# Squares in buffers of their own, the stretch between two loops moved into the first loop's block, and the maximum's matmuls over six units

**Profiler page.** How to read it: one execution, slowest core, us unless ns; L and a number is a source line. 1 busy time by engine, 2 the same in 40 slices (tenths; PEclk the granted TensorE clock), 3 DMA queues, 4 the chain that set the end, 5 groups by cost and what they waited for, 6 DMA issues and landing times. The chain is left out here.

```text
span 2576.8 us, 50024 instructions
## 1 busy us (share of the span) xinstructions
PE 2415.6 (94%) x14783; PEld 1220.9 (47%) x14783; DVE 1667.3 (65%) x2278; ACT 1431.4 (56%) x2074; POOL 1322.7 (51%) x1258
## 2 busy tenths in 40 slices
PE   5799999999999996889999999999999999999979
PEld 3244444444444442455555555455555555555544
DVE  4365566655656655677667677677676676776746
ACT  3355555555555551377467377376475574673742
POOL 2245555555555562148268177185383482681761
PEclk8799999999999997999999999999999999999979
DMA  4678888888888884055235144154253351451520
GB/s 111 204 210 240 238 242 238 240 244 233 243 233 233 234 227 141 1 139 139 62 101 140 32 127 122 40 135 101 60 137 72 90 138 49 112 140 28 135 58 33
DMA packets 398198, 367.31 MB, mean 143 GB/s; under 512 B 248930, under 2 KB 284338, under 8 KB 398146
## 3 DMA queue, kind: packets, MB, share of 16 engines
q1 hardware_dynamic: 365474, 252.87, 39.0%
q0 software_dynamic: 32672, 113.79, 13.6%
HBM read 178.86 MB, written 81.79 MB: 101 GB/s over the span
## 5 line engine op out<-in xcount | busy, mean ns | idle before, releaser
L1519 PE MATMUL bank<-xT_hi,w_pair 128*128 128x512 f16 x2048 | 630.7, 379 | 2.0 <-DVE conv L1884 2.0
L2103 POOL TENSOR_TENSOR g_t<-acum_slot,cb_diag 128x512 f32<-128x512 f32 x256 | 368.2, 1460 | 332.6 <-ACT acum_slot L1726 332.6
L948 ACT ACTIVATE probs<-bank 128x512 f32<-128x512 f32 x512 | 304.9, 597 | 359.2 <-PE bank L866 354.4
L1884 DVE SCALAR_TENSOR_TENSOR conv<-bank,chan,conv 128x510 f32<-128x510 f32 (+2 forms) x480 | 350.9, 744 | 113.0 <-ACT conv L1697 86.3
L1519 PE MATMUL bank<-xT_lo,w_pair 128*128 128x512 f16 x1024 | 388.1, 379 | 0.0
L1000 DVE TENSOR_REDUCE neg_max<-bank 128x2 f32<-128x512 f32 x512 | 324.4, 685 | 92.7 <-PE bank L846 92.3
L1519 PEld LDWEIGHTS bank<-xT_hi,w_pair 128*128 128x128 f16 x2048 | 201.0, 98 | 238.5 <-issue 9.4
L1657 PE MATMUL bank<-wout,gated_h 128*128 128x512 f16 x1024 | 306.0, 381 | 3.2 <-DVE gated_l L2081 2.5
L986 DVE SCALAR_TENSOR_TENSOR q_l<-bank,q_h 128x512 f16<-128x512 f32 x128 | 87.8, 686 | 197.5 <-ACT q_h L921 197.5
L2113 POOL TENSOR_TENSOR gated<-y,gate 128x512 f32 (+1 forms) x128 | 162.6, 1271 | 101.1 <-DVE y L1927 97.1
L2121 POOL TENSOR_TENSOR sq_sum<-sq_sum,y 128x512 f32<-128x512 f32 x128 | 196.5, 1535 | 32.4 <-ACT y L1736 22.4
(11 more groups left out here) (214 smaller groups left out, 4118.1 us busy)
## 6 DMA issues: line engine op xcount, KB each, us to landing
acum_slot<-acum_rows SPq DMA_DIRECT2D x128, 512.0 KB, 3.8
pair_raw<-_L_attn_b_in_proj_w_dram POOLq DMA_DIRECT2D x64, 512.0 KB, 5.8
pair_cut<-w_pair POOLq DMA_DIRECT2D x64, 512.0 KB, 3.6
rope_raw<-in_L_attn_a_Wq_rope_dram SPq DMA_DIRECT2D x64, 256.0 KB, 5.5
out_raw<-L_attn_b_out_proj_w_dram POOLq DMA_DIRECT2D x64, 256.0 KB, 6.6
q_b<-q_h SPq DMA_DIRECT2D x128, 128.0 KB, 2.3
q_a<-q_h SPq DMA_DIRECT2D x128, 128.0 KB, 2.4
q_a<-q_l SPq DMA_DIRECT2D x128, 128.0 KB, 2.6
```

The costliest lines, as they stand in the source:

```text
L948: nc.scalar.activation(probs[u][:, :, :].rearrange("p e q -> p (e q)"), st_bank[u % 2][:, :], ACT.Exp, scale=EXP_SCALE).then_inc(exp_done, 1)
L1519: last = nc.tensor.matmul(proj_bank(r, z, h)[:, :], x, w_, start=i == 0, stop=i == len(passes) - 1)
L1884: nc.vector.scalar_tensor_tensor(acc[:, :, back:], src[:, :, 0:256 - back], chan[:, ds(t0, 1), 3 - back], acc[:, :, back:], ALU.mult, ALU. ...
L2103: nc.gpsimd.tensor_tensor(g_t[u][:, :], acum_k[k][:, e, h * HALF:(h + 1) * HALF], cb_diag[:, 4 * h:4 * h + 4, :].rearrange("p t l -> p (t ...
```

**Timings so far.**

- median of 3 runs: 2574.85 us (2570.17 to 2576.22)
- profiled execution: 2578.36 us, its span 2576.8 us
- PE busy: 2415.6 us, 94%
- DVE, ACT, POOL busy: 65%, 56%, 51%
- granted TensorE clock, 980 to 1000 us, then 1000 to 1020 us: 0.50, 0.93
- DMA share, 200 to 980 us: 0.84 to 0.85

**Task.**

```
x = x + attention(layernorm(x))       # 128 heads; content 4 + rope 64 wide; rows of 128 queries
    scores = (q_c k_c + q_r k_r) / sqrt(68); out = softmax(scores) v; out @ Wo
x = x + ffn(layernorm(x))             # x @ (W + lora).T + bias
x = x + state_space(layernorm(x))     # 128 heads x 64, 8 groups, chunks of 128
    hBC = silu(conv4(proj)); Y = Y_diag + Y_off + hs * D
    g = Y * silu(gate); var = mean(g*g) over each group; g * rsqrt(var + eps) * norm_w; @ out_proj
x = x + ffn(layernorm(x))
```

**Modification.** Four things change. The square is written to `sq[h]` and no longer to `y[h]`; `skip` waits for the gate and not for the sum of squares, and ScalarE's square waits for the sum of the step before. `between` has no block and no buffers of its own: its parts for each engine are called at the end of the attention block's parts, its tiles are views of `vals`, and its halves `parts` are the `rope` tiles. The early load comes in step 58 instead of 62, the first 96 rows of `total` are inverted in VectorE's last step, and the last 32 rows are loaded as 128 x 256 (`late`), inverted in one instruction and spread by four matmuls of 256 columns. The eight combinations for the maximum lie in units 2 to 7 instead of 4 to 7.

```diff
+    EARLY = PAIRS - 6
...
+    def load_late(sp, sums):
+        for h in range(2):
+            for b in range(2):
+                at = 32 * (2 * h + b)
+                sp.dma_start(sums[at:at + 32, :], stored[96:P, b, 4, h]).then_inc(late_landed, 16)
+        for b in range(2):
+            sp.dma_start(mixed[:, DC - 1, :].rearrange("p (h b q) -> p h b q", h=2, b=2)[:, :, b, :],
+                         stored[96:P, b, 0:4]).then_inc(late_landed, 16)
...
+        rest = between(nc, m, rope, vals[:, :, :, :].rearrange("p t h v -> p (t h v)"), wo, wo_landed, mixed, total,
+                       out_landed, early_landed, late_landed, load_late, vslot_ready)
...
-                    if isinstance(pr, int) and pr == PAIRS - 2:
+                    if isinstance(pr, int) and pr == EARLY:
                         for j in range(2):
-                            sp.wait_ge(out_landed[j], 31 * 16 + 1)
+                            sp.wait_ge(out_landed[j], EARLY // 2 * 16 - 15)
                         load_mixed(sp, range(DC - 1), slice(0, 96), early_landed)
...
                 store(PAIRS - 1, PAIRS - 1)
+                rest.sync(sp)
...
                 walk(pool, step)
+                rest.gpsimd(pool)
...
-                        if u >= 4 and has(pr + 2):
-                            scores_for_max(pr + 2, k + 2, 2 * u - 8)
-                            scores_for_max(pr + 2, k + 2, 2 * u - 7)
+                        if has(pr + 2):
+                            for n in ((), (), (0,), (1,), (2,), (3,), (4, 5), (6, 7))[u]:
+                                scores_for_max(pr + 2, k + 2, n)
...
                 values(PAIRS - 1, PAIRS - 1, 1)
+                pe.wait_ge(q_lo, PAIRS * 2)
+                pe.wait_ge(max_done, PAIRS * 8)
+                pe.wait_ge(neg_out, PAIRS)
+                rest.tensor(pe, st_taken=(exp_done, PAIRS * 8), ot_taken=(ot_out, PAIRS))
...
+                    if isinstance(pr, int) and pr == PAIRS - 1:
+                        dve.wait_ge(vslot_ready, PAIRS)
+                        rest.invert_early(dve)
                     low_pair(pr, k)
...
+            def spread_late(h):
+                pe.wait_ge(mixed_done, h + 3)
+                for b in range(2):
+                    rows = slice(64 * h + 32 * b, 64 * h + 32 * b + 32)
+                    last = nc.tensor.matmul(spread_bank[2 + h][:, b * QUARTER:(b + 1) * QUARTER],
+                                            spread_w[:, rows, :].rearrange("p h v -> p (h v)"), late,
+                                            start=True, stop=True)
+                last.then_inc(spread, 1)
...
+            dve.wait_ge(late_landed, 16 * 6)
+            nc.vector.reciprocal(late[:, :], late[:, :]).then_inc(inverted_late, 1)
...
+    sq = [sb(f"squares{h}", [P, HALF]) for h in range(2)]
...
             def square(g, j, h):
                 act.wait_ge(gate_done, (g * GP + j) * 2 + h + 1 + CREDIT)
+                act.wait_ge(sq_done, (g * GP + j) * 2 - 2 + h + 1 + CREDIT)
                 alone(act, m.held)
-                nc.scalar.activation(y[h][:, :], gated[:, ds(j, 1), h * HALF:(h + 1) * HALF]
+                nc.scalar.activation(sq[h][:, :], gated[:, ds(j, 1), h * HALF:(h + 1) * HALF]
...
                 dve.wait_ge(y_ready, n * 4 + 2 * h + 2 + CREDIT)
-                dve.wait_ge(sq_done, n * 2 - 2 + h + 1 + CREDIT)
+                dve.wait_ge(gate_done, n * 2 - 2 + h + 1 + CREDIT)
...
-                nc.gpsimd.tensor_tensor(sq_sum[:, cols], sq_sum[:, cols], y[h][:, :], ALU.add).then_inc(sq_done, 1)
+                nc.gpsimd.tensor_tensor(sq_sum[:, cols], sq_sum[:, cols], sq[h][:, :], ALU.add).then_inc(sq_done, 1)
```

More of the change, by code:

```diff
@@ L587, in attention @@
     early_landed, late_landed = sem("mix_early_landed"), sem("mix_late_landed")
+    stored = out_rows.rearrange("n (e b v) (h q) -> (n e) b v h q", e=2, b=2, h=2)
+    def load_late(sp, sums):
[6 more added lines that the diff above has]
+                         stored[96:P, b, 0:4]).then_inc(late_landed, 16)
     def load_mixed(sp, groups, rows, landed):
-        stored = out_rows.rearrange("n (e b v) (h q) -> (n e) b v h q", e=2, b=2, h=2)
         for b in range(2):
@@ L972, in _ @@
                 take_outputs(PAIRS - 1, PAIRS - 1)
+                rest.scalar(act)
             @block.vector
@@ new lines, in _, with between, view, sem @@
+                rest.vector(dve)
+def between(nc, m, parts, place, wo, wo_landed, mixed, total, out_landed, early_landed, late_landed, load_late, vslot_ready):
+    used = [0]
+    def view(columns):
+        used[0] += columns
+        return place[:, used[0] - columns:used[0]]
+    def sem(n):
+        return m.sem("bt_" + n)
+    spread_w = view(4 * P).rearrange("p (h v) -> p h v", v=4)
+    stats = [view(TT * 6).rearrange("p (t x) -> p t x", t=TT) for s in range(2)]
+    moments = [view(TT * 2).rearrange("p (t x) -> p t x", t=TT) for s in range(2)]
+    rstd = [view(TT) for s in range(2)]
+    tile_n = [[view(D) for k in range(2)] for s in range(2)]
+    late = view(TOK // 4)
+    spread_set = sem("spread_set")
+    inverted_late, spread, mixed_done = (sem(n) for n in ("inverted_late", "spread", "mixed"))
+    rows_turned, chan_set = sem("rows_turned"), sem("chan_set")
+    (stats_done, moments_done, sd_done, rstd_done, recip_done, normed, turned, hi_done, lo_done, product, added,
+     biased) = m.stage_sems
+    was = dict(m.stage_counts)
+    for s in m.stage_sems:
+        m.stage_counts[s] += {recip_done: 4, biased: TT}.get(s, 2 * TT)
+    LAG = 2
+    def nth(signal, s, t):
+        before = min(t + 1, TT) + max(0, t - LAG) if s == 0 else min(t + LAG + 1, TT) + t + 1
+        return was[signal] + before
+    wo_bank, ffn_bank = (m.bank[5], m.bank[6]), (m.bank[7], m.bank[2])
+    turn_bank = ((m.bank[3], m.bank[4]), (m.bank[0], m.bank[1]))
+    spread_bank = (*ffn_bank, *turn_bank[1])
+    rows_bank = turn_bank[0][0]
+    QUARTER = TOK // 4
+    class Rest:
+        @staticmethod
+        def sync(sp):
+            sp.wait_ge(vslot_ready, PAIRS)
+            for k in range(2):
+                sp.wait_ge(out_landed[k], 32 * 16 + 1)
+            load_late(sp, late)
+            for k in range(2):
+                sp.wait_ge(m.cut_stored[k], 16 * PAIRS)
+            sp.wait_ge(m.bc_stored, 16 * (2 * GROUPS + 1))
+            sp.wait_ge(m.rows_landed, 16 * 5)
+            sp.dma_start(m.dt_w[:, :, :], m.bc_cut[2 * GROUPS], transpose=True).then_inc(m.rows_landed, 16)
+            turn_bc(m, sp, 0)
+            for n in range(2):
+                turn_pair(m, sp, n, n)
+            for p in range(2):
+                sp.dma_start(m.weff_kept[p], m.weff[p][:, :, :]).then_inc(m.weff_moved, 16)
+            sp.wait_ge(m.weff_moved, 32)
+        @staticmethod
+        def gpsimd(pool):
+            for t in range(TT):
+                pool.wait_ge(normed, nth(normed, 0, t))
+                nc.gpsimd.tensor_tensor(m.x[:, t, :], m.x[:, t, :], m.bias[:, :], ALU.add).then_inc(biased, 1)
+        @staticmethod
+        def tensor(pe, st_taken, ot_taken):
+            def turn_rows():
+                pe.wait_ge(m.rows_landed, 16 * 5)
+                pe.wait_ge(m.halves_set, 3)
+                conv = m.conv_rows[:, :].rearrange("t (p k) -> t k p", k=4)
+                for k in range(4):
+                    nc.tensor.transpose(rows_bank[:, k * NT:(k + 1) * NT], conv[:, k, :],
+                                        m.ident[0:NT, 0:NT])
+                nc.tensor.transpose(rows_bank[:, 4 * NT:5 * NT], m.bias_rows[:, :], m.ident[0:NT, 0:NT])
+                nc.tensor.matmul(rows_bank[:, 5 * NT:5 * NT + PAIRS], m.halves[:, :], m.skip_rows[:, :],
+                                 start=True, stop=True).then_inc(rows_turned, 1)
+            def spread_group(n, rows):
+                g, h = n // 2, n % 2
+                if n >= 4:
+                    pe.wait_ge(mixed_done, n - 3)
+                nc.tensor.matmul(spread_bank[n % 4][:, :],
+                                 spread_w[rows, 32 * g:32 * g + 32, :].rearrange("p h v -> p (h v)"),
+                                 total[rows, h * HALF:(h + 1) * HALF], start=True, stop=True).then_inc(spread, 1)
+            def spread_late(h):
[6 more added lines that the diff above has]
+                last.then_inc(spread, 1)
+            def out_product(t, groups):
+                if t >= 2:
+                    pe.wait_ge(added, nth(added, 0, t - 2))
+                for g in groups:
+                    last = nc.tensor.matmul(wo_bank[t % 2][:, :], mixed[:, g, t * P:(t + 1) * P], wo[:, g, :],
+                                            start=g == 0, stop=g == DC - 1)
+                if g == DC - 1:
+                    last.then_inc(product, 1)
+            def turn(s, t):
+                pe.wait_ge(normed, nth(normed, s, t))
+                if t >= 2:
+                    pe.wait_ge(lo_done, nth(lo_done, s, t - 2))
+                for c_ in range(DC):
```

(153 more changed lines are left out.)

232 lines of the change are left out of this document (removed).

**Forecast.** Where the change acts, TensorE was taken to set the pace, so only its idle time counted. 2574.85 - 17 (between the loops) - 18 (state space) - 8 (maxima) = 2531.9; stated as 2531 us, range 2508 to 2553.

**After the run.** The kernel now needs 1.7% less time.

The changed kernel takes 2527.49 us (median of 4 runs, 2524.63 to 2531.17) against 2573.21 us for the kernel before on the same chip. The ratio is 0.9826, with a 95% interval of 0.9809 to 0.9844: 45 us less, 40 to 49 by the interval. The profiled execution took 2524.63 us.

A forecast was written before the change was run, and what follows sets the result against it.

The forecast's parts named there:

- the stretch between the loops: Between attention and state space: TensorE idle time and slow matmuls come back, less the early load's charge; -17 us in sum.
- the state space: Skip sum waits for the gate only, no longer for GpSimd's previous squares (23.4 us in 44 TensorE waits); gain 18 us.
- spreading the maximum's matmuls over six units: Attention's loop: looks like 0.7 us x 62 pairs = 43 us, but put near 0.1 us a pair, 8 us.
- the early load's cost: Attention's loop: the early load falls into a step that still moves queries; charged 2 us.
- 16.8 us of idle time: Between the loops: TensorE waits 8.87 us for the block's end, 5.38 and 2.56 us for reciprocals; most goes.
- 3 us of a slow clock: Between the loops: twelve spread matmuls, 8.66 us, would take 5.2 us if TensorE never stood idle; some 3 us back.
- the two waits that the prediction saw left: Attention's pairs: about 0.35 and 0.3 us remain, as VectorE's queries' subtraction still precedes the first maximum.
- The way to the other side: Attention's loop: earlier maxima wait 0.8 us a pair for just-moved queries; 50 us, 2585 us; chance of slower overall 0.03.

**Why the forecast of 2531 us held, and which of its terms were off.**

The prediction was 2531 us and the time 2527.49 us. It summed three gains: 17 us for the stretch between the loops, 18 us in the state space, 8 us for spreading the maximum's matmuls over six units. The three ways of gaining were there, but that the sum came within 4 us is partly luck: the state space gave more than its term, the maxima less, and the early load's cost was four times what was charged. The 8 us for the maxima are also a slip: 0.1 us in each of 62 pairs is 6 us.

**The main cause is VectorE's wait in the state space, and its term was too small.** The prediction said that the skip sum waits for GpSimd's sum of the previous squares only because they lay in `y`, and that TensorE pays for it. With the wait alone put back into the changed kernel, the squares still in their own buffers, the time rose from 2527.49 to 2555.53 us and the state space from 1327.2 to 1359.0 us, its length before. With the squares and the shorter wait as the only change, the state space went from 1358.3 to 1327.8 us and the kernel became 22 us faster. So this part is worth 22 to 31 us, not 18. The step that was off is the price: it started from the idle time that the profile lists for TensorE behind this wait (23.4 us in 44 waits) and took 5 us off without a reason. The starts of TensorE's matmuls show all of it. A group of eight pairs took 179.06 us and takes 175.18 us, 3.9 us less, 31 us in eight groups. Of the 3.9 us, 2.9 are the six listed waits. Another 0.4 us are hidden in them: from the start of the transposes to the start of the outputs the six took 3.3 us more than the 0.97 us each that they take now, some 0.07 us a wait beyond the idle time listed. The last 0.6 us lie at the group's end, mostly in a wait that is listed elsewhere: for `rms`, which needs the last sum of squares. Before, then after (tile `rms`, who waited for it: us, times):

```profile
  PEld bank L1640: 6.6, 8
```

```profile
  PEld bank L1682: 2.7, 8
```

**Between the loops the sum held, and both parts were larger.** The prediction put 16.8 us of idle time and 3 us of a slow clock against 2 us for the early load. With the moved stretch alone, its early load with it, the kernel became 15 us faster (9 to 20). In the trace the stretch is 20.4 us shorter, and one attention step is some 7 us longer. What of it is the block's end, the early reciprocals or the packed late one was not tested apart. The clock behaved as assumed where the prediction looked. Before, TensorE was busy for 5.5 of the 10 us from 970 to 980 us, stood idle after the block's end, and its granted clock was 0.50 from 977 to 1000 us; after, it worked on and kept 1.00. The two lines are the same ten microseconds of the kernel before and of the changed one (stretch, length, busy PE, PEld, DVE, ACT, POOL, then granted clock, DMA share, GB/s):

```profile
980.00:990.00 10.00, 1.53 (x7) 1.20 (x7) 2.89 (x3) 1.08 (x4) 0.04 (x1) 0.50 0.45 163
```

```profile
980.00:990.00 10.00, 9.99 (x24) 4.39 (x24) 5.87 (x7) 2.04 (x4) 1.59 (x3) 1.00 0.83 226
```

0.50 is the lower of the two levels, 1.2 GHz, and 1.00 is 2.4 GHz; the twelve fp32 spread matmuls took 8.66 us beginning at the one and 5.42 us at the other. The Trainium skill, "TensorE: Matmul & The Clock Gate", section "What's actually happening", says that the half rate is what an idle array falls back to and that activity releases it; the two traces agree. The prediction left out that the clock also falls later in the stretch: summed over windows of 2 us it was at the lower level for some 35 us of the whole stretch before and for some 7 us after, in two spells near 1078 and 1088 us.

**The early load costs four times what was charged.** The prediction charged 2 us. One attention step of the changed kernel takes 21.86 us where the others take 13.30 us, and its trace shows why: SyncE issues the moves in one order, and the eight transfers of the load keep it busy from 919.4 to 925.5 us. The row of maxima for the next pair is written at 921.5 us, and its 4 KB transfer is issued only at 927.36 us and lands 9.4 us later, at 936.8 us, which is when TensorE starts again (936.83 us). Usually it is issued 1.8 us after the row and lands 5.2 us later, so some 4 us are lost in each of the two. The profile names another transfer (`q_a`) for that wait; issue and landing fit only this one. With the same eight transfers two at a time over four steps the kernel took 2521.63 us, about 6 us less, and had no such step; but a later one was 15.05 us long in place of 10.18 us, again behind a row of maxima. The Trainium skill, "DMA: Bandwidth & Descriptors", section "Queues, rings and completion order", says that each of the sixteen engines takes a queue's descriptors in the order of its ring; a transfer of 4 KB that lands after 9.4 us behind 2 MB of others fits that, but other queues moved data in the same time too, and no run tells the two apart.

**Spreading the maximum's matmuls brought little, for the reason given.** The prediction said that spreading the matmuls over six units does not help while VectorE subtracts the queries' halves before the first maximum, and gave 0.1 us in a step. With the spreading alone the kernel took 2569.23 us against 2570.73 us (ratio 0.9993, 0.9984 to 1.0003), and the usual step went from 13.38 to 13.30 us: 5 us by the trace, at most 4 us by the timing, where 8 were forecast. The reason was tested: with the subtraction moved behind the second maximum, the changed kernel's step fell to 13.01 us and its time to 2513.47 us. Of the two waits that the prediction saw left, 0.35 and 0.3 us, the subtraction held only one. What remains is one more wait of 0.3 us, two matmuls of 256 columns (the sixth maximum's) behind the fourth maximum in unit 6.

**The way to the other side did not come.** It was that the earlier maxima would meet queries not yet moved, for 0.8 us in each pair, and so 2585 us (the prediction's own terms with 50 us more give 2582). In the whole loop, the early load's step aside, TensorE waited for DMAs 1.9 us in two waits; and the usual step of 13.30 us leaves no room for such a wait.

The three parts alone, the squares, the moved stretch and the spreading, give 22 + 15 + 2 = 39 us; together they gave 45 us (40 to 49). The intervals of the parts reach 2 to 5 us to each side, so this is no sign that they help each other. Left open: why the squares alone are some 8 us short in the timing of what their trace shows, while the wait put back into the changed kernel costs 28 us by the medians and 30 by the ratios.

**What to carry to other kernels.**

Price a wait that recurs in every step from the starts of the matmuls on both sides of it, and look for other waits that hang on the same chain: here 23 us were listed, 3 more were hidden behind pipelined matmuls, and 5 stood under another tile. Do not take a discount without a reason. Before work is moved earlier for an engine, look at what stands ahead of the first consumer on the next engine; here the order of two VectorE instructions was worth 11 to 14 us on top of the spreading, and the spreading by itself at most 4. A bulk load that is issued from the engine that also issues small urgent transfers can delay them twice, at issue and on the way: two at a time instead of eight gave back 4 to 6 us here.

**What the runs showed of the hardware that I had not expected.**

A 4 KB transfer behind eight transfers of 192 to 256 KB landed after 9.4 us, where the usual time of the same transfer was 5.2 us. The eight kept SyncE issuing for 6.1 us.

A reciprocal of 128 partitions by 256 columns took 1.75 us, and one of 32 partitions by 256 columns about the same (the kernel before: 4.97 us for three in a row, 1.75 us for the fourth by itself). Four instructions on 32 rows became one on 128 rows:

```profile
1003.60 4.97 DVE L1272 RECIPROCAL total<-total 32x256 f32<-32x256 f32 x3
```
